# Eight-core macaron block: V product in 32-column tiles, and the opening laid out anew

**Trace summary.** How to read it: one execution, slowest core, us unless ns; L and a number is a source line. 1 busy time by engine, 2 the same in 40 slices (tenths; PEclk the granted TensorE clock), 3 DMA queues, 4 the chain that set the end, 5 groups by cost and what they waited for, 6 DMA issues and landing times.

```text
span 1351.8 us, 25948 instructions; the slowest of 8 cores (1340.9 to 1351.8 us)
## 1 busy us (share of the span) xinstructions
PE 1203.2 (89%) x7758; PEld 438.7 (32%) x7758; DVE 744.6 (55%) x1366; ACT 742.9 (55%) x932; POOL 432.4 (32%) x308
## 2 busy tenths in 40 slices
PE   2787858699889999999999999999999999989988
PEld 1332313233333333333333333333333333233333
DVE  4674277756645645554464654444665655554475
ACT  3354135146656666666666666666566666566601
POOL 3313152313502511340250341442350523415052
PEclk9888878999999999999999999999999999899999
DMA  9959844658335643654643664743564735456261
GB/s 250 311 175 255 254 108 131 135 152 208 78 102 145 171 110 130 187 107 145 172 106 98 148 148 92 189 125 110 161 183 156 223 98 180 121 179 168 67 176 78
DMA packets 209339, 207.27 MB, mean 153 GB/s; under 512 B 127283, under 2 KB 172339, under 8 KB 209206
## 3 DMA queue, kind: packets, MB, share of 16 engines
q1 hardware_dynamic: 202304, 202.42, 54.4%
q10 hardware_dynamic: 6902, 3.20, 0.9%
HBM read 117.49 MB, written 67.11 MB: 137 GB/s over the span
## 4 chain that ended last, share of the span: by engine, by line
PE 70%; DVE 9%; DMA 7%; issue 6%; ACT 4%; SPq 2%; POOL 1%; DVEq 0%; ACTq 0%; POOLq 0%
PE PS L942 14%; PE PS L929 13%; PE PS L847 10%; PE PS L869 10%; PE PS L984 7%; PE PS L952 7%; PE PS L877 6%; ACT PT L1221 2%; DMA vd<-VST 2%; DMA WP<-wte 2%; DMA WQKV<-od 1%; DVE BNS L1001 1%; DVE BNS L1002 1%; PE PS L973 1%; DVE PT L1108 1%
## 5 line engine op out<-in xcount | busy, mean ns | idle before, releaser
L1221 ACT ACTIVATE PT<-PS,MB 128x1024 bf16<-128x1024 f32 (+3 forms) x428 | 399.7, 989 | 200.4 <-PE PS L847 200.3
L942 PE MATMUL PS<-XT,WQKV 128*128 128x512 bf16 x1024 | 249.1, 391 | 16.9 <-DVE VST L1083 6.0
L929 PE MATMUL PS<-WF,XT 128*128 128x512 bf16 x1024 | 246.4, 390 | 7.1 <-DVE WF L1025 5.3
L1221 ACT ACTIVATE ATT<-PS,MB 128x1024 bf16<-128x1024 f32 x212 | 193.6, 964 | 99.2 <-PE PS L847 99.1
L705 POOL TENSOR_TENSOR SQ<-QKS 128x512 bf16<-128x512 bf16 x128 | 141.1, 1106 | 333.0 <-DVE QKS L1075 279.1
L847 PE MATMUL PS<-ATT 64*128 64x512 bf16 (+3 forms) x1280 | 187.9, 353 | 47.4 <-ACT PT L1221 21.6
L712 POOL TENSOR_TENSOR OTT<-OS,RR 128x512 bf16<-128x512 f32 x64 | 82.0, 1281 | 430.6 <-ACT RR L1233 430.5
L942 PEld LDWEIGHTS PS<-XT,WQKV 128*128 128x128 bf16 x1024 | 93.8, 100 | 144.2 <-issue 51.6
L689 POOL TENSOR_TENSOR XC<-XC,BF 128x1024 f32<-128x1024 f32 x48 | 104.5, 2180 | 107.0 <-DVE XN L1033 84.0
L929 PEld LDWEIGHTS PS<-WF,XT 128*128 128x128 bf16 x1024 | 94.5, 100 | 131.2 <-issue 36.4
L1060 DVE SCALAR_TENSOR_TENSOR XC<-PS,GG,XC 128x512 f32<-128x512 f32 x96 | 71.7, 750 | 106.5 <-PE PS L929 105.0
(11 more groups left out here) (103 smaller groups left out, 1123.4 us busy)
## 6 DMA issues: line engine op xcount, KB each, us to landing
XC<-x SPq DMA_DIRECT2D x30, 512.0 KB, 7.9
x1d<-XC SPq DMA_DIRECT2D x30, 512.0 KB, 5.3
XC<-x1d SPq DMA_DIRECT2D x18, 512.0 KB, 6.9
out<-XC SPq DMA_DIRECT2D x18, 512.0 KB, 4.9
ATT<-qd SPq DMA_DIRECT2D x64, 128.0 KB, 3.8
od<-OTT SPq DMA_DIRECT2D x64, 128.0 KB, 2.8
ATT<-kd SPq DMA_DIRECT2D x16, 512.0 KB, 5.7
ATT<-vd SPq DMA_DIRECT2D x16, 512.0 KB, 6.7
```

The source lines that it names most:

```text
L929: m = e.matmul(sbank(en), x[:, dc, t * 128:(t + 1) * 128], WF[:, dc, h * 512:(h + 1) * 512], start=(dc == 0), stop=(dc == DCN - 1))
L942: m = e.matmul(sbank(en), WQKV[:, int(w), dc, hp * 128:(hp + 1) * 128], XT2[:, i % 2, dc, :], start=(dc == 0), stop=(dc == DCN - 1))
L1221: e.activation(ptile(k)[:, 2 * m:2 * m + 2, off:512], PS[:, S_BANK + 2 * m:S_BANK + 2 * m + 2, off:512], AF.Exp, bias=MB[:, u // HPN, hp % ...
```

**Starting point.**

| | before |
|---|---|
| median of 3 runs | 1351.71 us (1350.88 to 1351.94) |
| the profiled execution, its span | 1353.36 us, 1351.8 us |
| TensorE (PE) busy | 1203.2 us, 89% |
| VectorE (DVE) busy | 744.6 us, 55% |
| ScalarE (ACT) busy | 742.9 us, 55% |
| GpSimd (POOL) busy | 432.4 us, 32% |
| DMA | 207.27 MB, mean 153 GB/s |
| PE busy in 0 to 200 us | 132 us |
| PE busy in 400 to 1250 us | 811.7 us |

**Task.**

```python
def layernorm(x):
    return (x - x.mean(-1)) / sqrt(x.var(-1) + 1e-5)

def ffn(x):                     # top 2 of 7 gate scores, every expert shares one weight
    s = softmax(x @ W_gate)
    w = top_k(s, 2); w = w / w.sum(-1)
    # the expert of a token is fixed by its index, capacity holds all of them
    return x @ W_shared.T + sum(w * (x @ W_expert.T)) + bias

def attn(x):                    # 16 heads of 64, causal, 2048 tokens
    q, k, v = x @ Wq.T + bq, x @ Wk.T + bk, x @ Wv.T + bv
    return softmax(mask(q @ k.T / 8)) @ v @ Wp.T + bp

x = x + 0.5 * ffn(layernorm(x))
x = x + attn(layernorm(x))
x = x + 0.5 * ffn(layernorm(x))      # x: (16, 2048, 1024), float32 in and out
```

**Modification.**

- The product with V is issued as four 32-column matmuls per key tile and not as two of 64 columns; the row sums already used 32-column tiles.
- Statistics of a tile after the first feed-forward layer are taken by halves, after each half of the product; the order of the opening is rewritten around it; tiles 4 and 5 are moved out of PSUM by VectorE.
- Two of the eight weight sums go from VectorE to GpSimd.
- The output weight WP (pieces 40 to 47) is no longer loaded and cast in the opening, but in chunks 2 to 6.
- V has three staging tiles and not two (NVT), paid for by LNR: the logarithm and the exponential of the row sum now work in place in RR.
- The loads of Q, K and V of a chunk are asked for two heavy products after its last V product (five in the first chunk), and the first quads of the new chunk come 6 (9) heavy products after it and no longer 4 (10).

```diff
-WSLOT = [j % 14 for j in range(32)] + [4, 5, 6, 7, 8, 9, 0, 1, 2, 3, 4, 5, 0, 1, 2, 3]
+WSLOT = [j % 14 for j in range(32)] + [4, 5, 6, 7, 8, 9, 0, 1] + [7, 8, 9, 8, 9, 9, 14, 15]
...
-    cast = list(range(16, 48))
+    cast = list(range(16, 40))
...
+        if i == 2:
+            aux[0] += [("wl", 40), ("wl", 41), ("wl", 42)]
...
         if e[0] == "v" and e[1] % 4 == 3 and e[2] == 1:
-            state["avail"] = START[HPN * (e[1] // 4) + HPN]
-            loads()
-            hold, state["before"] = 4 if e[1] > 3 else 10, START[HPN * (e[1] // 4)]
+            pend, wait = START[HPN * (e[1] // 4) + HPN], 2 if e[1] > 3 else 5
+            hold, state["before"] = wait + 4, START[HPN * (e[1] // 4)]
         if n > first and heavy[n]:
             p += 1
             hold -= 1
+            wait -= 1
+            if wait == 0:
+                state["avail"] = pend
+                loads()
...
-        VST = sb("VST", [128, 2, D], BF16)
-        BNS = sb("BNS", [128, 2, 12], F32)
+        VST = sb("VST", [128, NVT, D], BF16)
+        BNS = sb("BNS", [128, 8, 12], F32)
...
+        def sum_pieces(e, j):
+            h, m = divmod(j, 4)
+            a, b = 2 * j, 2 * j + 1
+            for p in (a, b):
+                e.wait_ge(d_wl[WSLOT[p]], 16 * (WUSE[p] + 1))
+            return e.tensor_tensor(WF[:, 2 * m:2 * m + 2, h * 512:(h + 1) * 512],
+                                   piece(a).rearrange("p (c f) -> p c f", c=2),
+                                   piece(b).rearrange("p (c f) -> p c f", c=2), ALU.add)
...
+                elif en in (("ws", 4), ("ws", 5)):
+                    sum_pieces(e, en[1]).then_inc(g_ws, 1)
...
                 for m in range(2):
                     off = k_off(c, j + m)
                     v = (j + m) * 128
-                    for h in range(2):
-                        e.matmul(PS[64 * h:64 * h + 64, O_BANK, off:512],
-                                 vv[:, v + 64 * h:v + 64 * h + 64], ptile(k)[:, 2 * m + h, off:512],
+                    for g in range(4):
+                        e.matmul(PS[32 * g:32 * g + 32, O_BANK, off:512],
+                                 vv[:, v + 32 * g:v + 32 * g + 32], ptile(k)[:, 2 * m + g // 2, off:512],
                                  start=(j + m == 0), stop=(j + m == end))
...
+            def half_stats(l, n, h):
+                i, t = divmod(n, 4)
+                b = n % 8
+                m = e.bn_stats(BNS[:, b, 6 * h:6 * h + 6], xtile(l, n)[:, h * 512:(h + 1) * 512])
+                if h:
+                    step(m)
+                    e.bn_aggr(MV[:, l, i % 2, t, :], BNS[:, b, :]).then_inc(v_s[l], 1)
...
-                    if n >= 2 and h == 0:
-                        e.wait_ge(d_v[n % 2], 16 * (n // 2))
+                    if n >= NVT and h == 0:
+                        e.wait_ge(d_v[n % NVT], 16 * (n // NVT))
...
-                        e.wait_ge(a_rc, u)
-                    was_read(e.activation(LNR[:, :], sbank(en), AF.Ln), en)
...
+                    rr = RR[:, u % 2, :]
+                    was_read(e.activation(rr, sbank(en), AF.Ln), en)
                     read_out(e, en)
+                    e.activation(rr, rr, AF.Exp, scale=-1.0).then_inc(a_rc, 1)
```

More of the change, by code:

```diff
@@ L27 @@
 NQK = 4
+NVT = 3
 NST = 6
@@ L101, in one_cast @@
             j = cast.pop(0)
-            o.extend([("wc", j)] + [("wl", k) for k in range(48) if WPREV[k] == j])
+            o.extend([("wc", j)] + [("wl", k) for k in range(40) if WPREV[k] == j])
     def ws(j):
-        o.extend([("ws", j)] + [("wl", k) for k in range(48) if WPREV[k] == 2 * j or WPREV[k] == 2 * j + 1])
+        o.extend([("ws", j)] + [("wl", k) for k in range(40) if WPREV[k] == 2 * j or WPREV[k] == 2 * j + 1])
     o += [("br", 0), ("bb", 0, 0), ("bb", 0, 1), ("st", 0), ("rt", 0, 0), ("bc0", 0)]
@@ L121, in a_order @@
     for n in range(4):
-        o += [("f", 0, n, 0), ("st", n + 4), ("rt", 0, n + 4)]
+        o += [("st", n + 4), ("rt", 0, n + 4), ("a", 0, n + 4)]
         if n:
-            o += [("a", 0, n + 3), ("xf", 0, n + 3)]
+            o.append(("f", 0, n - 1, 0))
     ws(4)
-    o += [("t", 0, 4), ("t", 0, 5), ("a", 0, 7), ("xf", 0, 7)]
+    o.append(("xf", 0, 4))
     ws(5)
-    o += [("t", 0, 6), ("t", 0, 7), ("ga", 0, 1)]
+    o += [("xf", 0, 5), ("f", 0, 3, 0), ("t", 0, 4), ("t", 0, 5), ("xf", 0, 6), ("t", 0, 6), ("xf", 0, 7), ("t", 0, 7)]
+    o += [("s1", n, 0) for n in range(4)] + [("ga", 0, 1)]
     ws(6)
-    o.append(("gb", 0, 1))
+    o += [("gb", 0, 1), ("f", 0, 4, 0), ("f", 0, 5, 0)]
     ws(7)
[L132 to L137, removed]
-            o.append(("a", 1, n - 1))
-        one_cast()
-        if n >= 4:
-            o.append(("t", 1, n - 4))
+    o += [("f", 0, 6, 0), ("f", 0, 7, 0)]
+    for n in range(4):
+        o += [("f", 0, n, 1), ("s1", n, 1), ("rt", 1, n)]
+        one_cast()
+        if n:
+            o.append(("a", 1, n - 1))
+            one_cast()
+    o += [("f", 0, 4, 1), ("a", 1, 3)]
+    one_cast()
+    o += [("f", 0, 5, 1), ("t", 1, 0), ("f", 0, 6, 1), ("t", 1, 1), ("t", 1, 2)]
+    one_cast()
+    o += [("f", 0, 7, 1), ("t", 1, 3)]
     for i in range(NCHUNK):
@@ L145, in a_order @@
             for t in range(4):
-                aux[t].append(("s1", 4 + t))
+                aux[t] += [("s1", 4 + t, 0), ("s1", 4 + t, 1)]
                 aux[6 + t] += [("a", 1, 4 + t), ("t", 1, 4 + t)]
-                aux[18 + t].append(("ld", 8 + t))
+                aux[12 + t].append(("ld", 8 + t))
             aux[4].append(("r", 1, 1))
             for n in range(8):
-                aux[8 + n].append(("sx", 0, n))
+                aux[2 + n].append(("sx", 0, n))
         elif i == 1:
@@ L173, in a_order @@
             aux[22].append(("gb", 0, i + 2))
+        if i == 2:
+            aux[0] += [("wl", 40), ("wl", 41), ("wl", 42)]
+            for t in range(3):
+                aux[12 + 2 * t].append(("wc", 40 + t))
+            aux[17] += [("wl", 43), ("wl", 44)]
+        if i == 3:
+            aux[8].append(("wc", 43))
+            aux[10] += [("wc", 44), ("wl", 45)]
+        if i == 4:
+            aux[8].append(("wc", 45))
+        if i == 6:
+            aux[8] += [("wl", 46), ("wl", 47)]
+            aux[18].append(("wc", 46))
+            aux[20].append(("wc", 47))
         if i == 7:
@@ L198, in a_order @@
                 o += [("f", 0, n, 0), ("f", 0, n, 1), ("sx", 0, n), ("rt", 1, n), v.pop(0), ("a", 1, n), ("t", 1, n)]
[L199 to L203, removed]
+                o += [[("n", 1, 1), ("ld", 14)], [("b1", 1), ("ld", 15)],
+                      [("b2", 1), ("rt", 0, 12), ("a", 0, 12), ("xf", 0, 12)],
+                      [("st", 14), ("rt", 0, 13), ("a", 0, 13), ("xf", 0, 13)]][t]
+            o += [v.pop(0), ("st", 15), ("rt", 0, 14), ("rt", 0, 15), ("a", 0, 14), ("xf", 0, 14), v.pop(0)]
+            o += [("t", 0, 12), ("t", 0, 13), ("a", 0, 15), ("xf", 0, 15), v.pop(0), ("t", 0, 14), ("t", 0, 15)]
+            o += [v.pop(0), ("ga", 0, 3), ("gb", 0, 3)] + ffn_order(0, 3)
         elif 2 <= i < 6:
@@ L299, in make_order @@
     total = sum(heavy[first + 1:end + 1])
-    p = hold = 0
+    p = hold = wait = pend = 0
     late = []
@@ L363 @@
 ATTENDED = {_e for _e in ORDER[ORDER.index(("oe", NUNIT - 1)):] if _e in SHARED}
+ON_DVE = {("t", 0, 4), ("t", 0, 5)}
 ON_ACT = {("a", 0, _n) for _n in range(4, 8)}
@@ L451, in build_program @@
         DSB = sb("DSB", [128, 2, 512], BF16)
-        LNR = sb("LNR", [128, 512], F32)
         RR = sb("RR", [128, 2, 512], F32)
@@ L494, in build_program @@
         CASTS = [DSB[0:1, :, :].rearrange("p c f -> p (c f)"), OTT[0:1, :, :].rearrange("p c f -> p (c f)"),
-                 LNR[0:1, :].bitcast(BF16)]
+                 VST[0:1, 2, :]]
         BROAD = [BF, BV, BP]
@@ L502, in piece @@
                 return STG[:, b, :]
+            if b >= 14:
+                return XC[:, b - 14, :]
             return STP[:, b - 6, :] if b < 10 else STV[:, b - 10, :]
@@ L545, in build_program @@
         v_c = sem("v_const")
-        d_wl = [sem("d_wl%d" % i) for i in range(14)]
+        d_wl = [sem("d_wl%d" % i) for i in range(16)]
         d_xa = [sem("d_xa%d" % i) for i in range(8)]
@@ L552, in build_program @@
         d_qk = [sem("d_qk%d" % i) for i in range(NQK)]
-        d_v = [sem("d_v%d" % i) for i in range(2)]
+        d_v = [sem("d_v%d" % i) for i in range(NVT)]
         d_al = [sem("d_al%d" % i) for i in range(4)]
@@ L566, in build_program @@
         v_ws = sem("v_wsum")
+        g_ws = sem("g_wsum")
         v_s = [sem("v_stats%d" % l) for l in range(3)]
@@ L619, in old_tile_free, with summed @@
             return xt(l, i)[:, :, t * 128:(t + 1) * 128]
+        def summed(e, j):
+            e.wait_ge(v_ws, j + 1 - 2 * (j > 5) - (j - 3) * (3 < j < 6))
+            if j > 3:
+                e.wait_ge(g_ws, min(2, j - 3))
+        def sum_pieces(e, j):
[6 more added lines that the diff above has]
+                                   piece(b).rearrange("p (c f) -> p c f", c=2), ALU.add)
```

(62 more changed lines are left out.)

**Predicted.** TensorE was taken to bound the kernel where the V product changes, busy 811.7 of 850 us. From 1351.7 us, 27 us (V tiles), 13 us (stores) and 2 us (sums, half statistics) go: about 1310 us, range 1288 to 1336.

**Outcome.** Change in run time: -4.5%.

The changed kernel takes 1292.91 us (median of 4 runs), where the kernel before takes 1351.83 us. The ratio is 0.9549, 95% interval 0.9509 to 0.9589: 4.5% or 61 us less. One of the four runs, 1433.72 us, in which the cores of one die showed a lower clock, counts in that median but, like every such run, in no ratio here; the other three lie between 1286.14 and 1294.66 us.

What follows compares the result with a forecast made beforehand.

Steps and rivals of the forecast that it cites:

- the opening: Before attention: fewer VectorE waits for V and Q stores, 13 us, and sums on GpSimd with half statistics, perhaps 2 us.
- The price per quad: V product on TensorE: one of four tile-shape changes, 0.11 us each, goes in 320 quads; 35 us, 27 us counted.
- my 17.4 us: Waits for the exponential already there before the change, expected to take back some of the 35 us.
- The stores: Opening: VectorE's waits of 14.0 us for a V store and 9.7 us for a Q store mostly go; 13 us counted.
- The rest: The sums on GpSimd and the half statistics: perhaps 2 us.

**Why the prediction was right, and where its sizes were off.**

**The price per quad.** I read from the row starts that a change of tile shape on TensorE costs about 0.11 us and said that with V in 32-column tiles one of four such changes per quad goes, 35 us in 320 quads, of which 27 us would reach the time. This was right. With only the V product changed, the row sums start 0.10 us sooner after it, TensorE is busy for 31.5 us less from the first to the last scores, and the kernel is 26 us faster (ratio 0.9806, interval 0.9774 to 0.9838). The attention stretch itself, from the first to the last scores, gets 22.6 us shorter there, and 26.8 us shorter where the narrow tiles are the last part to be added. What is lost is lost where I had put it, in waits for the exponential, 28.3 us before and 38.3 us with the narrow tiles (my 17.4 us counted only one of the two tiles that hold it, and a part of the stretch). That it is the change of shape and not the width shows in the kernel with the row sums widened to 64 columns: they, too, start 0.46 us after the V product and no longer 0.55 us.

The Trainium skill, page "TensorE: Matmul & The Clock Gate", in Part 3 on row and column tiling, gives 2.38 times the speed for three column tiles of 32 and a few ns for each further tile. The trace agrees that such tiles run side by side: eight matmuls with 512 columns each take 0.45 us, two rounds of four. What a change of shape costs is read from this case's rows alone, and it is the whole gain of the narrow tiles.

**The main cause, the opening.** In the change the first scores matmul starts at 141.9 us and not at 177.8 us (medians of the eight cores), and with all of the change but the V product the kernel is 37 us faster (ratio 0.9725), more than half of the whole gain. Of the 35.9 us, 22.5 us lie between the first V product and the first scores (52.6 us before, 30.1 us after), where TensorE had waited 5.98 and 11.05 us for VectorE, which waited 14.0 and 9.7 us for stores of V and Q to land. I gave the opening 15 us, 13 us for the stores and 2 us for the rest. The mechanism held, but both terms were too small.

- *The stores.* The two waits of VectorE were the right ones. With output weight, V tiles and attention loads put back together both return (15.0 and up to 10.8 us), the way from the first V product to the first scores takes 51.8 us again, the first scores start 23.5 us later, and the kernel loses 16.5 us, with an uncertainty of about 6 us from the two ratios. I had 13 us. What I did not see is that the parts don't add: the weight early again alone costs 1.6 us and the loads at once alone 2.6 us by the ratios (0.9561 and 0.9568 against 0.9549, with intervals that overlap).
- *The rest.* "Perhaps 2 us" for the sums on GpSimd and the half statistics was the term that was furthest off. The kernel with the three parts put back still has the narrow tiles and the new order of the work, at a ratio of 0.9671; the narrow tiles alone give 0.9806. The difference is 18 us, with an uncertainty of about 5 us. TensorE's timeline shows where some of it comes from. Before (the row at 55.82 is cut by its window, the group goes on):

```profile
34.74 9.34 PE L929 MATMUL PS<-WF,XT 128*128 128x512 bf16 x32 [5.27 <-DVE WF L1025]
...
55.82 6.45 PE L929 MATMUL PS<-WF,XT 128*128 128x512 bf16 x20
...
87.01 15.71 PE L942 MATMUL PS<-XT,WQKV 128*128 128x512 bf16 x64 [5.40 <-ACT XT L1155]
```

  and after:

```profile
29.52 9.71 PE L982 MATMUL PS<-WF,XT 128*128 128x512 bf16 x32 [1.36 <-DVE WF L660]
...
43.03 7.07 PE L982 MATMUL PS<-WF,XT 128*128 128x512 bf16 x32
57.22 12.97 PE L982 MATMUL PS<-WF,XT 128*128 128x512 bf16 x48 [7.12 <-DVE WF L660]
...
78.57 15.66 PE L995 MATMUL PS<-XT,WQKV 128*128 128x512 bf16 x64 [3.14 <-ACT XT L1207]
```

  The second four tiles need their statistics, their transposes and only the first half of the weight. Before, they were multiplied from 55.8 us on, behind a stretch in which VectorE alternated between the statistics, the residual of the first tiles and the weight sums; after, from 43.0 us on, while the second half of the weight is still being loaded. When its last sum is there, at 57.2 us, TensorE has only the second halves left. The Q product starts 8.1 us earlier (median of the cores), but only about 4 us of this are the order: from the first matmul of the feed-forward to the first of Q it is 48.6 us after and 52.3 us before. The other 4.4 us come from an earlier start of the feed-forward, and the kernel with only the V product changed, which has the old order, shows such a start as well (28.5 us, against 33.6 us before and 29.2 us after). I looked at the waits for stores and read the region ahead of them as filled with work, though TensorE was busy for only 21.5 us of its 20 to 60 us.

**What stays open.** Against the kernel with narrow tiles alone, the kernel with three parts put back starts its first scores 9.1 us earlier, 4.5 us of it between the feed-forward and Q, so its 18 us are not all in the opening. About 7 us are in the attention stretch (1068.9 us against 1075.7 us), which also differs in the order inside the second chunk, in when residuals are stored and tokens loaded, and in the half statistics. No run parts these, and none parts the half statistics from the sums on GpSimd. None puts back the third V tile alone, so how the 16.5 us divide is open too.

**Why the total still fitted.** I predicted 1310 us, and 1292.91 us came, inside the range of 1288 to 1336 us, near its lower end. By the ratios the narrow tiles gave 26 us where I had 27 us, the stores 16.5 us for 13 us, and the rest 18 us for 2 us. It was the width of the range that held the total, and not the size of the terms of the opening.

**What to carry to other kernels.**

Cost groups of small matmuls by the distance from the first start of one to the first start of the next, and compare it with the number of rounds: what is left over is the change of tile shape, and putting neighbours into one shape saves it even if that doubles the instructions. Before leaving an opening at "a few us", ask what TensorE could have multiplied while it waited for the last operand: products that need only half of a weight can go ahead of it. Where several causes feed one queue, put them back together as well as one by one, since here two of three cost about 2 us each when put back alone, while the three together cost 16.5 us. Put back each of them, too: here the third, the number of V tiles, was not, and the question which part mattered stays open.

**What the runs showed of the hardware.**

After some waits TensorE is slower for a while, so that a gap can cost more than its length. The first sixteen V matmuls of the opening, before and then after:

```profile
127.23 5.30 PE L952 MATMUL PS<-WQKV,XT 128*128 128x512 bf16 x16 [3.69 <-ACT WQKV L1174]
```

```profile
113.47 3.61 PE L1005 MATMUL PS<-WQKV,XT 128*128 128x512 bf16 x16 [0.93 <-ACT WQKV L1226]
```

The same work takes 5.30 us behind a wait of 3.69 us and 3.61 us behind one of 0.93 us. The mean granted clock was 0.68 in the first of these stretches, so a part of it ran at the lower of the two levels, and 1.00 in the second. The length of the wait alone doesn't decide: these sixteen matmuls, of the change and of the kernel with the output weight early, ran at 0.68 behind the shorter wait and at 1.00 behind the longer:

```profile
96.22 5.30 PE L995 MATMUL PS<-XT,WQKV 128*128 128x512 bf16 x16 [1.99 <-ACT WQKV L1226]
```

```profile
94.43 3.61 PE L981 MATMUL PS<-XT,WQKV 128*128 128x512 bf16 x16 [2.46 <-ACT WQKV L1212]
```

The mean granted clock up to the first scores was 0.89 before and 0.95 after (the windows 0 to 181 us and 0 to 144 us). I had priced the opening's waits by their length alone.

Four matmuls in 32-column tiles with four different moving tiles run at the pace of one: in the kernel before, the four of the row sums, 512 columns each, take 0.33 us up to the next group, change of shape included, where four plain ones take 0.86 us. And eight weight loads with eight matmuls fit into 0.45 us, so that twice the instructions cost TensorE nothing there.
